# Row numbers loaded ahead, more row tiles, and the feed-forward residual by transposes, in a one-core audio tower block

## The chip, the cores and the metric

The kernel runs on one core of one Trainium2 chip. Its metric is the device time of one launch in microseconds (us). The core has TensorE (PE, with a row of its own for weight loads, PEld), VectorE (DVE), ScalarE (ACT), GpSimd (POOL) and SyncE (SP). SP issues most of the transfers. Each engine works through its own list in order, and the lists are tied together by semaphores.

## The reference

The input is eight sequences of 375 rows of 128 numbers. Three layers follow each other; the last two are added to what came in.

```python
# token layer: three convolutions, norm, feed-forward, norm, max over 3 rows
y = layer_norm(conv(silu(conv3(silu(conv(x))))) + x, g_conv, b_conv)
ff = gelu(y @ w_ff1.T + b_ff1) @ w_ff2.T + b_ff2
h = max_over_3_rows(layer_norm(ff + y, g_ff, b_ff))          # 373 rows are left
# attention layer
xn = layernorm(h)
h = h + softmax((xn @ Wq + bq) * scale @ (xn @ Wk + bk).T) @ xn
# mixture of eight experts, two of them for each row
xn = layernorm(h)
top_w, top_idx = top_k(softmax(relu(xn @ gw1 + gb1) @ gw2 + gb2), 2)
h = h + sum over e of combine[:, e] * (gelu(xn @ we1[e] + be1[e]) @ we2[e] + be2[e])
```

All of it is in 32-bit floats.

## The kernel before

Each engine's work is a list of pieces written out by hand, such as `a6.3` or `T.12` (a name and a number); a loop in each engine's function walks through its list and emits the instructions of each piece. The lists PE_ORDER, DVE_ORDER, ACT_ORDER, POOL_ORDER and SP_ORDER therefore set the order of everything.

**Token layer and attention.** They go sequence by sequence. The piece a6 (lines 1069 to 1077) makes the second feed-forward product and its residual for one sequence, in three tiles of 125 rows: for each tile a product of the hidden layer `f1` with the weights (line 1073), and into the same sums a product of `y_t` with the identity matrix (line 1075), which adds y turned back to rows. VectorE takes the norm's statistics from these sums.

**Experts, dense and sparse.** Three sequences (0, 6, 7) go through all eight experts: pieces D1 and D2 on PE, lines 1179 and 1186. The other five are sparse. VectorE finds each row's two experts and its place (rk, line 899). GpSimd scatters the rows, 30 indirect transfers (scat, line 541), into a DRAM table `xs` with one region for each expert. From the counts VectorE makes the table `tab_x` (line 948): the first rows of 29 further blocks.

**The blocks.** `xs` is worked off in 37 blocks of 128 rows. For block n: SP loads the rows into a tile `blk_x` (piece lx, lines 426 to 436) and, for the 29 last blocks, the weights into one of seven tiles `blk_w` (piece lw, lines 437 to 445). PE transposes the rows (T, line 1195), ScalarE or VectorE copies them out, PE makes the first product (L1, line 1202), ScalarE its gelu, PE the second product (L2, line 1211), VectorE adds the bias into `yblk` (yv, line 953), and GpSimd scatters the rows to `ys` (so, line 546), by the row numbers that lie in the last column of `blk_x`. At the end SP reads `ys` back (yl) and VectorE adds up (fin).

Blocks 0 to 7 lie at fixed rows; for the others SP reads the row from `tab_x` into a register just ahead of the load:

```python
wait_so(sp, n - SLOTS)
row = CAP * n if n < E else sp.value_load(tab_x[0:1, n - E:n - E + 1], ...)
row_of_block[n] = row
sp.dma_start(blk_x[i][:], xs[bass.ds(row, BLK), :]...).then_inc(s_bx[i], 16)
```

There are ten `blk_x` tiles (SLOTS), and one semaphore for each; a load waits until the scatter of the block ten before has landed (`wait_so`, line 351). The first load waits for all 30 scatters to xs (line 429). PE's list places dense pieces D1 and D2 between the pieces T, L1 and L2 of the blocks. `w` are products without use that PE runs early on.

Of the kernel before, what the change touches and what calls it, by code (L numbers as in the profile page):

```python
# [5 lines left out]
B, T, D = 8, 375, 128  # L6
# [4 lines left out]
E, H = 8, 256  # L11
NJ = 3
P = T // NJ
# [27 lines left out]
BLK = 128  # L41
NT = BLK // 128
# [4 lines left out]
CAP = 2048  # L47
assert MOST < CAP // BLK
ROWS_X = E * CAP
KMAX = MOST - 1  # L50
WROW = 2 * H + HC + D
XW = D + 1
SLOTS = 10
WSLOTS = 7
YBUF = 6
YG = 3
# [65 lines left out]
so.23 so.24 so.25 so.26 so.27 so.28 so.29 so.30 so.31 so.32 so.33 so.34 so.35 so.36  # L122
"""
SP_ORDER = """
c4.1 c4.2 c4.3 c4.4 c4.5 lx.0 lx.1 lx.2 lx.3 lx.4 lx.5 lx.6 lx.7 lx.8 lw.8 lx.9 lw.9 lx.10 lw.10 lx.11 lw.11
lx.12 lx.13 lw.12 lx.14 lw.13 lw.14 lx.15 lx.16 lw.15 lx.17 lw.16 lx.18 lw.17 lx.19 lx.20 lw.18 lw.19 lw.20
lx.21 lx.22 lw.21 lw.22 lx.23 lx.24 lw.23 lx.25 lw.24 lw.25 lx.26 lx.27 lx.28 lw.26 lw.27 lw.28 lx.29 lx.30
lw.29 lx.31 lw.30 lx.32 lw.31 lx.33 lw.32 lx.34 lw.33 lx.35 lw.34 od.0 lx.36 lw.35 lw.36 yl.0 yl.1 yl.2 yl.3
out.0 od.1 out.1 yl.4 out.2 out.3 out.4 od.2
"""  # L130


# [9 lines left out]
def pieces(order):  # L142
    for word in order.split():
        name, n = word.split(":")[0].split(".")
        yield name, int(n)
# [25 lines left out]
def audio_tower(nc, x, xt, wc, wm, we, wf1, wf2, wq, wk, gw1, gw2, b64, b128, b_rows, gb2, we1, we2, be2, out):  # L171
# [3 lines left out]
    with ExitStack() as ctx:  # L175
# [3 lines left out]
        def sem(name):  # L179
            return ctx.enter_context(nc.semaphore(name))  # L180


        xs = nc.dram_tensor("xs", (ROWS_X, XW), fp32).ap()
# [11 lines left out]
        wf2_p = sb("wf2_p", [128, 2, D])  # L195
# [17 lines left out]
        ident = sb("ident", [128, 128])  # L213
# [13 lines left out]
        y_t = xt_sb  # L227
        f1 = sb("f1", [128, 2, T])
# [48 lines left out]
        tab_x = sb("tab_x", [1, NDYN], i32)  # L277

        blk_x = [sb(f"blk_x{i}", [128, NT, XW]) for i in range(SLOTS)]
# [46 lines left out]
        s_scat = sem("s_scat")  # L326
        s_yl = [sem(f"s_yl{i}") for i in range(YG)]
        s_out = sem("s_out")
        s_bx = [sem(f"s_bx{i}") for i in range(SLOTS)]
        s_bw = [sem(f"s_bw{i}") for i in range(WSLOTS)]  # L330
        s_so = [sem(f"s_so{i}") for i in range(YBUF)]

        def wait(eng, name, value):
            if value > 0:
                eng.wait_ge(S[name], value)
# [47 lines left out]
        @block.sync  # L383
        def _(sp):
            def load_xt(q):
                sp.dma_start(xt_sb[:, 2 * q:2 * q + 2, :], xt[:, 2 * q:2 * q + 2, :]).then_inc(s_xt[q], 16)


            sp.dma_start(wc_p[:], wc).then_inc(S["wc"], 16)
            load_xt(0)  # L390
            for s in range(2):
                sp.dma_start(we_d[HALF[s], :], we).then_inc(S["we"], 16)
            load_x(sp, 0)
            load_xt(1)
            sp.dma_start(rows6[:], b_rows[:, 0:6 * D].rearrange("o (r d) -> (o r) d", d=D)).then_inc(S["rows6"], 16)
            sp.dma_start(wf1_p[:], wf1).then_inc(S["wmid"], 16)
            for s in range(2):
                sp.dma_start(wf2_p[HALF[s], s, :], wf2).then_inc(S["wmid"], 16)
            load_x(sp, 1)
            for q in range(2, Q):  # L400
                load_xt(q)
                load_x(sp, q)
            sp.dma_start(gw1_p[:], gw1).then_inc(S["wt"], 16)
            for s in range(2):
                sp.dma_start(gw2_p[HALF[s], s, :], gw2).then_inc(S["wt"], 16)
            sp.dma_start(gb2_sb[:], gb2.broadcast_to([P, NJ * E])).then_inc(S["wt"], 16)
            sp.dma_start(w_all[:, :, 0:H], we1.rearrange("e p h -> p e h")).then_inc(S["wt"], 16)
            for c in range(HC):
                sp.dma_start(w_all[:, :, H + c * D:H + (c + 1) * D],
                             we2[:, c * 128:(c + 1) * 128, :].rearrange("e p d -> p e d")).then_inc(S["wt"], 16)  # L410
            sp.dma_start(w_all[:, :, 2 * H + HC:WROW], be2.unsqueeze(0).broadcast_to([128, E, D])).then_inc(S["wt"], 16)
            sp.dma_start(be2_sb[:], be2).then_inc(S["wt"], 16)
            sp.wait_ge(S["blank"], 2)
            sp.dma_start(xs.rearrange("(q p r) d -> p q (r d)", p=128, r=RI),
                         blank[:].rearrange("p r d -> p (r d)").unsqueeze(1).broadcast_to([128, PER // RI, RI * XW]))\
                .then_inc(s_blank, 16)
            row_of_block = {}
            for name, n in pieces(SP_ORDER):
                if name == "c4":
                    k = SPARSE.index(n)  # L420
                    wait_nth(sp, "xn4", n)
                    if k >= 2:
                        sp.wait_ge(s_copy[k % 2], 32 * (k // 2))
                    for lo, hi in SPLIT:
                        sp.dma_start(rows_x[lo:hi, k, 1, :, 0:D], rows_x[lo:hi, k, 0, :, 0:D]).then_inc(s_copy[k % 2], 16)
                if name == "lx":
                    i = n % SLOTS
                    if n == 0:
                        sp.wait_ge(s_scat, 16 * NI * NS)
                    if n == E:  # L430
                        wait(sp, "tab", 1)
                    wait_so(sp, n - SLOTS)
                    row = CAP * n if n < E else sp.value_load(tab_x[0:1, n - E:n - E + 1], min_val=0, max_val=ROWS_X - BLK)  # L433
                    row_of_block[n] = row
                    sp.dma_start(blk_x[i][:], xs[bass.ds(row, BLK), :].rearrange("(p t) d -> p t d", t=NT))\  # L435
                        .then_inc(s_bx[i], 16)
                if name == "lw":
                    k = n - E
                    if k == 0:
                        wait(sp, "tab", 1)  # L440
                        sp.wait_ge(S["be1"], 1)
                    if k >= WSLOTS:
                        wait(sp, "yv", n + 1 - WSLOTS)
                    sp.dma_start(blk_w[k % WSLOTS][:], w_all[:, bass.ds(row_of_block[n] // CAP, 1), :].rearrange("p o d -> p (o d)"))\  # L444
                        .then_inc(s_bw[k % WSLOTS], 16)
                if name == "yl":
                    if n == 0:
                        for m in range(NB - YBUF, NB):
                            wait_so(sp, m)
                    if n >= YG:  # L450
                        wait(sp, "ob", n - YG + 1)
                    for lo, hi in SPLIT:
                        sp.dma_start(yg[lo:hi, n % YG, :, :],
                                     ys[2 * T * n:2 * T * (n + 1), :]
                                     .rearrange("(s p j) d -> p s (j d)", s=2, j=NJ)[lo:hi]).then_inc(s_yl[n % YG], 16)
                if name in ("out", "od"):
                    if name == "out":
                        wait(sp, "ob", n + 1)
                        b = SPARSE[n]
                    else:  # L460
                        wait(sp, "da", E * (n + 1))
                        b = DENSE[n]
                    for lo, hi in ((0, SPLIT[0][1]), (SPLIT[0][1], P - 1)):
                        sp.dma_start(out[b, 0:TP - 1, :].rearrange("(p j) d -> p (j d)", j=NJ)[lo:hi],
                                     h2[lo:hi, b, :]).then_inc(s_out, 16)
                    sp.dma_start(out[b, TP - 1:TP, :], h2[P - 1:P, b, 0:D]).then_inc(s_out, 16)
            sp.wait_ge(s_out, 48 * B)
# [505 lines left out]
        def _(pe):  # L973
# [18 lines left out]
            for name, n in pieces(PE_ORDER):  # L992
                b, s = n // 2, n % 2
                if name == "w":

                    f = claim(name, n)
# [72 lines left out]
                if name == "a6":  # L1069
                    wait(pe, "f1", b + 1)  # L1070
                    f = claim(name, n, nth("n2", n))
                    for j in range(NJ):
                        pe.matmul(f[0:P, j * D:(j + 1) * D], f1[:, b % 2, j * P:(j + 1) * P], wf2_p[:, s, :],  # L1073
                                  start=True, stop=False)
                        last = pe.matmul(f[0:P, j * D:(j + 1) * D], y_t[:, n, j * P:(j + 1) * P], ident[:],  # L1075
                                         start=False, stop=True)
                    last.then_inc(S["a6"], 1)
                if name == "a7":
# [110 lines left out]
                    last.then_inc(S["D2"], 1)  # L1189
                if name == "T":  # L1190
                    i = n % SLOTS
                    pe.wait_ge(s_bx[i], 16 * (n // SLOTS + 1))
                    f = claim(name, n, nth("xT", n))
                    for t in range(NT):
                        last = pe.transpose(f[:, t * 128:(t + 1) * 128], blk_x[i][:, t, 0:D], ident[:])  # L1195
                    last.then_inc(S["T"], 1)
# [61 lines left out]
```

## Time and profile before

| | us |
|---|---|
| median of 3 runs | 234.21 (232.6 to 235.28) |
| profiled execution, its own time | 232.6 |
| its span | 230.6 |
| PE busy in the span | 213.5 |
| VectorE busy | 149.8 |
| ScalarE busy | 137.5 |
| GpSimd busy | 119.9 |

The span runs from the first to the last instruction of the profiled execution; 2.0 us of its time lie around it. Busy time of PE holds the modelled ends of pipelined matmuls, so a full PE need not be at its peak. The matrix products of 32-bit floats appear as two instructions each, transposes as one.

### The profile page before, as it was taken

The numbers are of one execution on the slowest core, as the hardware profiler recorded it, in microseconds if no ns is written. First come the engines' busy times: TensorE is split into PE (matmuls) and PEld (weight loads), VectorE is DVE, ScalarE is ACT, GpSimd is POOL, SyncE is SP. The second block draws the span as 40 slices with busy tenths as digits, with TensorE's granted clock in tenths as the row PEclk, the third lists the DMA queues.
The fourth block names the chain that finished last, engine by engine and source line by source line (L and its number), as shares of the span: only waits on it lengthen the run. The fifth ranks groups of instructions, "written<-read, shape, count | busy, mean of one in ns | idle before, by whom it ended". The sixth has DMA issues, their size and how long they took to land.

```text
span 230.6 us, 5449 instructions
## 1 busy us (share of the span) xinstructions
PE 213.5 (93%) x1587; PEld 172.0 (75%) x1587; DVE 149.8 (65%) x680; ACT 137.5 (60%) x311; POOL 119.9 (52%) x171
## 2 busy tenths in 40 slices
PE   6898899999999998999899969999999699999993
PEld 4574679679678845786768947978998578889873
DVE  1069699998889968988679484762272121344995
ACT  2124997998987988547676016884446446444250
POOL 7536466625522378778767760665455444562000
PEclk9999999999999999999999999999999999999999
DMA  5999999920010111113111114556676577642762
GB/s 129 245 250 301 333 402 406 400 100 3 0 33 3 35 33 46 48 25 94 48 37 43 46 42 127 190 194 233 200 266 214 194 250 240 209 141 84 222 189 74
DMA packets 27295, 35.33 MB, mean 153 GB/s; under 512 B 5387, under 2 KB 20036, under 8 KB 27267
## 3 DMA queue, kind: packets, MB, share of 16 engines
q1 hardware_dynamic: 23137, 30.79, 41.3%
q0 software_dynamic: 3680, 4.04, 6.6%
q8 instruction: 13, 0.21, 0.4%
q10 hardware_dynamic: 450, 0.16, 0.3%
q14 instruction: 15, 0.12, 0.2%
HBM read 10.61 MB, written 14.34 MB: 108 GB/s over the span
## 4 chain that ended last, share of the span: by engine, by line
PE 53%; SPq 13%; POOL 11%; issue 10%; DVE 5%; DMA 5%; ACT 2%; DVEq 0%; POOLq 0%; ACTq 0%
POOL xs L541 10%; PE PS L1179 6%; PE PS L1121 5%; PE PS L1103 5%; PE PS L1186 5%; SPq L433 5%; SPq L444 5%; PE PS L986 4%; PE PS L1202 3%; SPq L435 3%; PE PS L1211 3%; PE PS L998 3%; PE PS L1073 2%; PE PS L1075 2%; PE PS L1110 2%
## 5 line engine op out<-in xcount | busy, mean ns | idle before, releaser
L546 POOL DMA_INDIRECT ys<-yblk,blk_x x37 | 36.0, 973 | 36.3 <-DVE yblk L953 29.0
L517 POOL TENSOR_TENSOR rstd<-mv,mhalf 125x3 f32<-125x3 f32 x32 | 27.8, 874 | 36.6 <-DVE mv L696 36.4
L541 POOL DMA_INDIRECT xs<-rows_x,pos_x x30 | 36.2, 1206 | 10.5 <-issue 9.2
L659 ACT ACTIVATE gd<-PS,bias 128x373 f32<-128x373 f32 x48 | 27.0, 573 | 21.8 <-PE PS L1179 18.3
L1179 PE MATMUL PS<-xt_sb,w_all 128*128 128x373 f32 x96 | 37.6, 485 | 1.3 <-ACT xt_sb L639 0.7
L1186 PEld LDWEIGHTS PS<-w_all,gd 128*125 128x125 f32 x288 | 33.6, 187 | 3.7 <-ACT gd L659 1.3
L1186 PE MATMUL PS<-w_all,gd 128*125 128x128 f32 x288 | 34.6, 273 | 0.8 <-ACT gd L659 0.8
L670 ACT ACTIVATE gb_t<-PS,blk_w 128x128 f32<-128x128 f32 x58 | 18.2, 368 | 22.5 <-PE PS L1211 12.3
L953 DVE TENSOR_TENSOR yblk<-PS,blk_w 128x128 f32<-128x128 f32 x29 | 8.4, 290 | 28.1 <-PE PS L1211 27.9
L927 DVE SCALAR_TENSOR_TENSOR x_sb<-PS,comb,x_sb 125x128 f32<-125x128 f32 x72 | 20.7, 344 | 4.2 <-PE PS L1186 3.5
L1179 PEld LDWEIGHTS PS<-xt_sb,w_all 128*128 128x128 f32 x96 | 15.2, 190 | 4.9 <-issue 1.4
L1103 PE MATMUL PS<-xn_t,q_t 128*125 128x373 f32 x48 | 18.8, 492 | 0.0
L1121 PEld LDWEIGHTS PS<-xn,prob_t 125*125 125x125 f32 (+1 forms) x144 | 16.7, 187 | 2.0 <-issue 1.8
L1121 PE MATMUL PS<-xn,prob_t 125*125 125x129 f32 (+1 forms) x144 | 17.3, 274 | 0.7 <-ACT prob_t L635 0.6
L1211 PE MATMUL PS<-blk_w,gb_t 128*128 128x128 f32 x116 | 17.9, 278 | 0.0
L1211 PEld LDWEIGHTS PS<-blk_w,gb_t 128*128 128x128 f32 x116 | 15.8, 191 | 2.7 <-ACT gb_t L670 0.7
L1202 PE MATMUL PS<-xb_t,blk_w 128*128 128x128 f32 x116 | 17.5, 277 | 0.2 <-issue 0.2
L1202 PEld LDWEIGHTS PS<-xb_t,blk_w 128*128 128x128 f32 x116 | 15.2, 191 | 1.8 <-issue 0.5
L828 DVE TENSOR_REDUCE nmax<-PS 125x1 f32<-125x373 f32 x24 | 12.6, 540 | 3.6 <-PE PS L1103 3.5
L629 ACT ACTIVATE prob<-PS,nmax 125x373 f32<-125x373 f32 x24 | 12.6, 578 | 3.2 <-DVE nmax L828 3.0
L998 PEld LDWEIGHTS PS<-ident 128*128 128x128 f32 x58 | 9.3, 239 | 5.2 <-issue 2.6
L1195 PE MATMUL PS<-ident,blk_x 128*128 128x128 f32 x37 | 10.0, 284 | 3.0 <-DMA blk_x<-xs 3.0
(201 smaller groups left out, 424.7 us busy)
## 6 DMA issues: line engine op xcount, KB each, us to landing
blk_w<-w_all SPq DMA_DIRECT2D x29, 321.0 KB, 2.9
xs<-blank SPq DMA_DIRECT2D x1, 8256.0 KB, 25.3
blk_x<-xs SPq DMA_DIRECT2D x37, 64.5 KB, 1.9
yg<-ys SPq DMA_DIRECT2D x5, 336.0 KB
xt_sb<-in_xt SPq DMA_DIRECT2D x4, 375.0 KB, 6.4
x_sb<-in_x SPq DMA_DIRECT2D x4, 336.0 KB
out<-x_sb SPq DMA_DIRECT2D x8, 168.0 KB
w_all<-in_we SPq DMA_DIRECT2D x1, 1024.0 KB
```

Of the source, the lines that this page charges most:

```text
L517: pool.tensor_tensor(rstd[i][:, n % 2, :], mv[i][:, n % 2, :, 1], mhalf[:], ALU.pow)\
L541: pool.indirect_dma_start(xs, bass.IndirectOffsetOnAxis(ap=pos_x[:, b // 2, s, i:i + 1], axis=0), rows_x[:, k, s, j, :], None).then_inc(s_ ...
L546: pool.indirect_dma_start(ys, bass.IndirectOffsetOnAxis(ap=blk_x[n % SLOTS][:, t, D:XW].bitcast(u32), axis=0), yblk[n % YBUF][:, t, :], No ...
L659: act.activation(gd[:, k % GD, c, 0:TP], of("D1", n)[:, 0:TP], ACT.Gelu, bias=bias128[:, 2 + k % E * HC + c:3 + k % E * HC + c]).then_inc( ...
L670: last = act.activation(gb_t[n % 2][:, c, :], of("L1", n)[:, c * BLK:(c + 1) * BLK], ACT.Gelu, bias=w[:, 2 * H + c:2 * H + c + 1])
L927: last = dve.scalar_tensor_tensor(flat(h2[:, b, :])[j], flat(of("D2", n)[0:P, :])[j], w[:, j, b % 2, e:e + 1], flat(h2[:, b, :])[j], ALU.m ...
L1103: pe.matmul(f[0:P, 0:TP], q_t[:, s, OFF[j]:OFF[j] + P], xn_t[:, s, :], start=True, stop=True)\
L1121: last = pe.matmul(f[0:P, j * (D + 1):(j + 1) * (D + 1)], prob_t[0:ROWS[c], s, c, OFF[j]:OFF[j] + P], xn3[0:ROWS[c], s, c, :], start=(c == ...
L1179: pe.matmul(f[:, 0:TP], w_all[:, k % E, c * 128:(c + 1) * 128], x32[:, DENSE[k // E], 0:TP], start=True, stop=True).then_inc(S["D1"], 1)
L1186: last = pe.matmul(f[0:P, j * D:(j + 1) * D], gd[:, n % GD, c, OFF[j]:OFF[j] + P], w_all[:, n % E, H + c * D:H + (c + 1) * D], start=(c == ...
L1202: last = pe.matmul(f[:, c * BLK:(c + 1) * BLK], w[:, c * 128:(c + 1) * 128], xb_t[n % 2][:], start=True, stop=True)
L1211: last = pe.matmul(f[:, t * D:(t + 1) * D], gb_t[n % 2][:, c, t * 128:(t + 1) * 128], w[:, H + c * D:H + (c + 1) * D], start=(c == 0), sto ...
```

## The change

Three things change. First, SP gets 29 new pieces `rg.8` to `rg.36` ahead of its first block load: each reads one row number of `tab_x` into a register of its own, and the first waits for the table. The loads and the weight loads then use these registers; their order stays. Second, there are 18 `blk_x` tiles in place of ten, so that a load waits for the row scatter 18 blocks back; the semaphores of the loads stay ten (LOADS), and so a load also waits until PE has transposed the block ten before it. Third, in a6 the residual comes first, as a transpose into the sums, and the product with the hidden layer is added to it.

```diff
-SLOTS = 10
+SLOTS = 18
+LOADS = 10
...
 SP_ORDER = """
-c4.1 c4.2 c4.3 c4.4 c4.5 lx.0 lx.1 lx.2 ...
+c4.1 c4.2 c4.3 c4.4 c4.5 rg.8 rg.9 ... rg.35 rg.36 lx.0 lx.1 lx.2 ...
...
-        s_bx = [sem(f"s_bx{i}") for i in range(SLOTS)]
+        s_bx = [sem(f"s_bx{i}") for i in range(LOADS)]
...
-            row_of_block = {}
+            row_of_block = {n: CAP * n for n in range(E)}
             for name, n in pieces(SP_ORDER):
+                if name == "rg":
+                    if n == E:
+                        wait(sp, "tab", 1)
+                    row_of_block[n] = sp.value_load(tab_x[0:1, n - E:n - E + 1], min_val=0, max_val=ROWS_X - BLK)
...
-                    if n == E:
-                        wait(sp, "tab", 1)
+                    wait(sp, "T", n - LOADS + 1)
                     wait_so(sp, n - SLOTS)
-                    row = CAP * n if n < E else sp.value_load(tab_x[0:1, n - E:n - E + 1], min_val=0, max_val=ROWS_X - BLK)
-                    row_of_block[n] = row
-                    sp.dma_start(blk_x[i][:], xs[bass.ds(row, BLK), :].rearrange("(p t) d -> p t d", t=NT))\
-                        .then_inc(s_bx[i], 16)
+                    sp.dma_start(blk_x[i][:], xs[bass.ds(row_of_block[n], BLK), :].rearrange("(p t) d -> p t d", t=NT))\
+                        .then_inc(s_bx[n % LOADS], 16)
...
-                        pe.matmul(f[0:P, j * D:(j + 1) * D], f1[:, b % 2, j * P:(j + 1) * P], wf2_p[:, s, :],
-                                  start=True, stop=False)
-                        last = pe.matmul(f[0:P, j * D:(j + 1) * D], y_t[:, n, j * P:(j + 1) * P], ident[:],
+                        pe.matmul(f[0:P, j * D:(j + 1) * D], y_t[:, n, j * P:(j + 1) * P], ident[:], start=True, stop=False,
+                                  is_transpose=True)
+                        last = pe.matmul(f[0:P, j * D:(j + 1) * D], f1[:, b % 2, j * P:(j + 1) * P], wf2_p[:, s, :],
                                          start=False, stop=True)
...
-                    pe.wait_ge(s_bx[i], 16 * (n // SLOTS + 1))
+                    pe.wait_ge(s_bx[n % LOADS], 16 * (n // LOADS + 1))
```

SP's list around the first dynamic block, before (`rows_x<-rows_x` is the copy of c4.5, `ISA` a register instruction):

```order
L425 DMA rows_x<-rows_x 13x3x128
L435 DMA blk_x<-xs 128x129 [waits s_scat]
L435 DMA blk_x<-xs 128x129 x7
L433 TENSOR_LOAD tab_x [waits s_tab]
L433 ISA x2
L435 ISA
L435 DMA blk_x<-xs 128x129
L444 ISA [waits s_be1,s_tab]
L444 DMA blk_w<-w_all 128x642
```

The same place in the changed kernel (its line numbers differ a little: 419 is the register read, 433 the load, 441 the weights):

```order
L426 DMA rows_x<-rows_x 13x3x128
L419 TENSOR_LOAD tab_x [waits s_tab]
L419 ISA x2
L419 TENSOR_LOAD tab_x
L419 ISA x2
L433 DMA blk_x<-xs 128x129 [waits s_scat]
L433 DMA blk_x<-xs 128x129 x7
L433 ISA
L433 DMA blk_x<-xs 128x129
L441 ISA [waits s_be1]
L441 DMA blk_w<-w_all 128x642
```

The pair of read and `ISA x2` stands there 29 times in a row; two are shown. The reads have moved from in between the block loads to ahead of all of them, the eight loads at fixed rows among these.

PE's list at a6, before (`f` is the hidden layer, `xt_sb` holds y):

```order
L1073 MATMUL PS<-wf_p,f 125x128
L1075 MATMUL PS<-ident,xt_sb 125x128
L1073 MATMUL PS<-wf_p,f 125x128
L1075 MATMUL PS<-ident,xt_sb 125x128
L1073 MATMUL PS<-wf_p,f 125x128
```

and in the changed kernel:

```order
L1070 MATMUL PS<-ident,xt_sb 125x128
L1072 MATMUL PS<-wf_p,f 125x128
L1070 MATMUL PS<-ident,xt_sb 125x128
L1072 MATMUL PS<-wf_p,f 125x128
L1070 MATMUL PS<-ident,xt_sb 125x128
```

The two have changed places within each tile; the rows do not say that the first is now a transpose. Nothing else moved on PE.

## Rows read from the trace of the kernel before

**Rows 1.** The page's first part: busy us, share of the span, instructions.
```profile
PE 213.5 (93%) x1587; PEld 172.0 (75%) x1587; DVE 149.8 (65%) x680; ACT 137.5 (60%) x311; POOL 119.9 (52%) x171
```
**Rows 2.** Table by stage: stretch, length, busy time by engine, clock, DMA share, GB/s.
```profile
38.00:60.00 22.00, 21.98 (x154) 17.51 (x153) 20.36 (x92) 20.12 (x42) 11.53 (x24) 1.00 0.45 175
...
137.00:207.00 70.00, 66.15 (x482) 57.16 (x483) 27.56 (x118) 38.55 (x118) 34.10 (x36) 1.00 0.61 203
```
**Rows 3.** Chain of waits, 25 to 80 us: start us, length us, what.
```profile
25.47 0.22 PE PS L1075 x2
...
38.98 0.32 PE PS L986 x3
...
78.91 0.22 PE PS L1075 x2
```
**Rows 4.** Timeline of SP, 130 to 195 us: start us, length us, engine, line, what, count.
```profile
137.08 5.12 SPq L435 DMA_DIRECT2D blk_x<-xs  x9
...
192.62 0.35 SPq L435 DMA_DIRECT2D blk_x<-xs  x1
...
194.40 0.35 SPq L435 DMA_DIRECT2D blk_x<-xs  x1
```
**Rows 5.** Chain of waits, 176 to 192 us.
```profile
179.55 1.99 DMA blk_x<-xs
...
186.25 0.53 SPq L433
...
187.08 0.05 SPq L435
...
188.32 0.27 SPq L433
...
188.88 0.04 SPq L435
```
**Rows 6.** PE's idle time before the block transposes: page's groups, then the waits.
```profile
L1195 PE MATMUL PS<-ident,blk_x 128*128 128x128 f32 x37 | 10.0, 284 | 3.0 <-DMA blk_x<-xs 3.0
...
PEld PS L1195 <- DMA blk_x<-xs: 5.0, 8, 1.4
```
**Rows 7.** Waits of SP's queue: who for whom, us in total, times, longest.
```profile
SPq L435 <- DMA xs<-rows_x,pos_x: 30.8, 1, 30.8
SPq L433 <- DMA ys<-yblk,blk_x: 1.7, 2, 1.4
```
**Rows 8.** Instructions of the row table and its reads: ns min/median/max, first and last start.
```profile
L948 DVE TENSOR_SCALAR tab_x<-adj x1: 172/172/172, 126.1 to 126.1; 1x29 int32<-1x29 f32 x1
...
L433 SPq TENSOR_LOAD <-tab_x x29: 262/307/737, 140.8 to 199.1; - x29
L433 SPq FUSED_REGOPS  x29: 152/156/189, 141.4 to 199.6; - x29
L433 SPq SEQ_ASSERT  x29: 18/18/37, 141.6 to 199.8; - x29
```
**Rows 9.** Timeline of PE, 132 to 160 us, at the first block transpose.
```profile
139.16 0.27 PE L1195 MATMUL PS<-ident,blk_x 128*128 128x128 f32 x1
```
**Rows 10.** PE's last matmuls (timeline), and the table by stage at the end.
```profile
224.24 2.79 PE L1186 MATMUL PS<-w_all,gd 128*125 128x128 f32 x24
...
229.00:230.00 1.00, 0.00 (x0) 0.00 (x0) 0.00 (x0) 0.00 (x0) 0.00 (x0) 1.00 0.53 162
230.00:231.00 1.00, 0.00 (x0) 0.00 (x0) 0.00 (x0) 0.00 (x0) 0.00 (x0) 0.65 0.00 0
```
**Rows 11.** Timeline of PE, 2 to 17 us.
```profile
2.04 2.48 PE L998 MATMUL PS<-ident 128*128 128x128 f32 x10 [2.04 <-DVE comb_t L710]
...
8.84 2.20 PE L1015 MATMUL PS<-hc,wm_d 64*64 64x192 f32 x24 [0.96 <-issue]
10.97 1.56 PE L998 MATMUL PS<-ident 128*128 128x128 f32 x8
...
15.74 1.21 PE L1015 MATMUL PS<-hc,wm_d 64*64 64x192 f32 x24
```

More of the change, by code:

```diff
@@ L124 @@
 SP_ORDER = """
[L125 to L129, printed above, removed]
+c4.1 c4.2 c4.3 c4.4 c4.5 rg.8 rg.9 rg.10 rg.11 rg.12 rg.13 rg.14 rg.15 rg.16 rg.17 rg.18 rg.19 rg.20 rg.21 rg.22 rg.23 rg.24 rg.25 rg.26 rg.27 rg.28 rg.29 rg.30 rg.31 rg.32 rg.33 rg.34 rg.35 rg.36 lx.0 lx.1 lx.2 lx.3 lx.4 lx.5 lx.6 lx.7 lx.8 lw.8 lx.9 lw.9 lx.10 lw.10 lx.11 lw.11 lx.12 lx.13 lw.12 lx.14 lw.13 lw.14 lx.15 lx.16 lw.15 lx.17 lw.16 lx.18 lw.17 lx.19 lx.20 lw.18 lw.19 lw.20 lx.21 lx.22 lw.21 lw.22 lx.23 lx.24 lw.23 lx.25 lw.24 lw.25 lx.26 lx.27 lx.28 lw.26 lw.27 lw.28 lx.29 lx.30 lw.29 lx.31 lw.30 lx.32 lw.31 lx.33 lw.32 lx.34 lw.33 lx.35 lw.34 od.0 lx.36 lw.35 lw.36 yl.0 yl.1 yl.2 yl.3 out.0 od.1 out.1 yl.4 out.2 out.3 out.4 od.2
 """
@@ L439, in _ @@
                     if k == 0:
-                        wait(sp, "tab", 1)
                         sp.wait_ge(S["be1"], 1)
```

## The prediction

> **What bounds the kernel now.** I read the page's first part, a table by stage, then the chain of waits stage by stage, and last the sync engine's (SP's) own rows. TensorE (PE) is the busiest engine of the whole [rows 1], and by stage it is nearly full from 38 us on, 66.15 of 70 us in the stage of the sparse blocks, at a granted clock of 1.00 [rows 2]. So a step gains what it takes off PE's own work, or off a wait in which PE stands idle, and no more. Two places matter.
>
> From 25 to 79 us the chain of waits runs almost only through PE, and each residual product of the feed-forward block stands on it: 0.22 us for two pieces, first at 25.47, last at 78.91, 24 such pairs [rows 3]. From 137 us on, the sparse blocks run. There the chain runs through SP, because SP reads each block's row number, then issues the load, then the weights [rows 4, 5]. That does not make SP worth what the chain gives it. PE has dense work in between, and stands idle before the block transposes for only 3.0 us by its own row and 5.0 us by the row of its weight loads [rows 6].
>
> **The residual by transposes.** Before, one product was two pieces of 0.109 us (0.22 for two). A transpose of the same size is one piece: three of them take 0.32 us, 0.107 each [rows 3]. The change keeps the product with the hidden layer and replaces 24 pairs by 24 transposes, in the same place: 24 x (0.22 - 0.107) = 2.6 us less on PE. The trace holds no transpose that opens a sum, so the bounds are 2.6 (the stretch is PE's) and 0 (VectorE and ScalarE set the pace instead). I take 2.0, near the upper end, since the chain names PE at all 24 places but goes through ScalarE and VectorE in between. Nothing else is queued differently: PE's order is kept, and the wait for the hidden layer stands ahead of both pieces as it did. The scatters of GpSimd and the table of row numbers hang on this stretch and move forward with it.
>
> The rows make a transposed piece half the price of a product. The Trainium skill (TensorE: Matmul & The Clock Gate, section Terms) says that transpose mode is four times faster for FP32. By that the saving would be 3.9 us, an estimate; the transposes of this trace at 0.107 do not agree with it, and I go by them.
>
> **The row numbers, loaded ahead.** Before, each of 29 dynamic block loads had a register read, a register instruction and a check ahead of it on SP. From a read's start at 188.32 to the first instruction that stays with the load, at 188.88, is 0.56 us; this goes [rows 5]. From 192.62 to 194.40 a pair of loads takes 1.78 us of SP [rows 4]; it falls to 1.2 us. 29 pairs then need 35 us of SP, in a stage in which PE is busy for 66.15 [rows 2]. SP runs ahead until a free slot holds it. The two new holds are light: a load waits for the transpose ten blocks back, which PE has long done, and for the row scatter eighteen back instead of ten, so the 1.7 us that SP spent on that wait [rows 7] go too. The weights still wait for the output seven blocks back. So the waits before the transposes go: between 3.0 and 5.0 us, I take 4.0, the middle, since PE's row counts the drain of its pipeline as busy and the weight row counts loads that would have been early.
>
> **What it costs at the front.** All 29 reads now stand ahead of the first block load in SP's queue, eight static loads among those behind them that need no table at all. Can they be covered? SP stood waiting 30.8 us for the scatters before the first load at 137.08 [rows 4, 7], but the table of row numbers is written at 126.1 us and takes 0.17 [rows 8]. That leaves 10.8 us of cover, from 126.3 to 137.1. The list needs 29 x 0.56 = 16.2 us. It ends at 142.5, and the first load goes out 5.4 us late. Before, the first block transpose ran at 139.16, 2.1 us after the load's issue [rows 9]; this fits the 1.99 us that later loads take to land [rows 5]. So it now starts at 144.6. PE runs its list in order: the dense products behind that transpose cannot pass it. The whole 5.4 us is idle PE, and nothing covers it. An earlier table moves both ends of this alike.
>
> The price of one read is the term I am least sure of. The 29 reads took 0.262 to 0.737 us, median 0.307 [rows 8]. The fast ones stand where loads and weights alternate, the slow ones where several DMAs of SP went out just before. In the new list no DMA of SP is in front, so I take the fast kind. Bounds: 0.43 each, the least of the three instructions without gaps (12.5 us, the first load 1.7 us late), and 0.83, a slow read (186.25 to 187.08 [rows 5]; 24 us, 13 us late).
>
> **And the clock.** In no row of before does PE stand idle for 5.4 us between two matmuls. The nearest row is the end: the last matmuls end at 227.0, the granted clock is 1.00 in 229 to 230 and 0.65 in 230 to 231, so it had fallen to half, 1.2 GHz, within that [rows 10]. I expect it to fall in the new gap as well. What it costs is read from the start of the program, where the same 24 matmuls take 2.20 us at 8.84 and 1.21 at 15.74 [rows 11], half speed, though the clock column has no lower value there. PE was at work without a break from 8.84 to 12.5 before it was fast: 3.6 us, of which half is lost, 1.8 us. Bounds: 0 (it does not fall), and half of 2.04 to 12.5, 5.2 us. I take 1.8, since after the gap PE's work is as dense as from 8.84 on.
>
> **The sum.** -2.0 (residual) - 4.0 (waits) + 5.4 (late first load) + 1.8 (clock) = +1.2 us. The profiled execution took 232.6 us, its span 230.6 and 2.0 around it; with the change 233.8. The median of the runs shown is 234.2, 1.6 above that execution, so against it I predict 235.4 us. After the gap nothing new is late: PE's list goes on in its order, and the outputs hang on it.
>
> **The rivals.**
> - *Slower, by the clock.* PE comes back at half clock and stays there as long as at the start: 5.2 in place of 1.8, so +4.6 us, 238.8 us. For it: the first blocks are a chain of transposes, copies and activations that leaves PE gaps. Against it: dense products stand between. It decides when the loss passes 2.9 us. Chance 0.25.
> - *Slower, by the reads.* They take the slow kind's 0.83 each: the first load is 13 us late, +9 us, 243 us. For it: the slowest read alone took 0.737, and the cause is not in the rows. Against: the median is near the fast kind. Chance 0.08.
> - *No change, the clock holds.* -0.6 us, 233.6 us. For it: the waits for blocks of up to 1.4 us left the clock at 1.00 [rows 2, 6]. Against it: the fall at the end [rows 10]. Chance 0.14.
> - *No change, the transposes cost half of what they do elsewhere.* At 0.055 in place of 0.107 [rows 3] they save 24 x (0.22 - 0.055) = 3.9 us, 1.3 more than in the sum: -0.1 us, 234.1 us. For it: they stand among products, not in a row of transposes. Against it: the trace has them at 0.107 in every group of three. Chance 0.03. The rule of the Trainium skill above (TensorE: Matmul & The Clock Gate, section Terms) would have it so.
> - *Faster: the list is hidden.* If consecutive reads overlapped, at 0.30 each, they would need 8.7 us and fit in the 10.8; no gap, no clock: -6.0 us, 228.2 us. Against it: every read of before is followed by an instruction that uses it, and they stand in a row, never two at once. Chance 0.10, with the case that both gains come out at their upper ends and the reads at 0.43.
>
> **The numbers.** My forecast has 0.40; it lies within 1%, close to its edge. About 1% (2.3 us) is what a measurement of this kernel can tell from no change. Of the forecast 0.33 stays within the bound and 0.07 passes it on the slow side. Within 1%: 0.33 + 0.14 + 0.03 = 0.50. Slower: 0.07 + 0.25 + 0.08 = 0.40. Faster: 0.10. The range leaves out the slow reads and the hidden list: 232.8 (held clock, the residual at 2.6) to 240.0 us (the first rival and a little dearer reads).
>
> **What would show it.** A gap of 5 to 6 us on PE before the first block transpose, with SP's register reads in one run from the table's end; 0.55 to 0.60 us from read to read; a granted clock under 1.00 in the stretch behind it; no wait of PE for block loads after the first; the feed-forward pieces at 0.33 in place of 0.44 us, and the first scatter some 2 us before 85. I am wrong if the first block load goes out by 138 (the list is hidden), if PE waits for blocks or weights later all the same, or if the scatters start no earlier.

## The result, and the profile after

The changed kernel is slower: 236.49 us, median of 12 runs (234.66 to 237.76), against 232.58 us for the kernel before in 12 runs (231.24 to 235.28). The ratio is 1.0149, its 95% interval 1.0111 to 1.0187, so 3.5 to 3.9 us by ratio and medians. (The median of 234.2 us shown at first was of three of these runs. All ratios here leave disturbed executions out, so they need not be the quotient of two printed medians.) The profiled execution took 235.01 us, its span 233.2.

Page of the changed kernel, first part (busy us, share of the span, instructions), and the slices of the second part for PE and its clock:

```profile
PE 211.3 (91%) x1563; PEld 169.4 (73%) x1563; DVE 150.5 (65%) x680; ACT 137.5 (59%) x311; POOL 120.0 (51%) x171
...
PE   6897999999999989899999823999999999999993
...
PEclk9999999999999999999999985799999999999999
```

PE has 24 instructions fewer, as the residual promised, and 2.2 us less busy time [rows 1], though a part of that time now runs at half clock. But a hole of one to two slices stands behind the middle, and the granted clock falls with it. The timeline of PE over that place (start us, length us, engine, line, operation, tiles, count, idle time before):

```profile
136.15 0.49 PE L983 MATMUL PS<-ident,xn 125*128 125x125 f32 x3
143.48 0.48 PE L1192 MATMUL PS<-ident,blk_x 128*128 128x128 f32 x1 [6.85 <-DMA blk_x<-xs]
...
145.42 1.06 PE L1199 MATMUL PS<-xb_t,w_all 128*128 128x128 f32 x4
...
149.44 0.61 PE L1199 MATMUL PS<-xb_t,w_all 128*128 128x128 f32 x4
```

PE stands 6.85 us before the first block transpose, where before it stood not at all [rows 9]. The same four matmuls then take 1.06 us at 145.42 and 0.61 at 149.44. By stretch (length, busy time by engine, granted clock, DMA share, GB/s):

```profile
130.00:137.00 7.00, 4.69 (x30) 3.20 (x28) 6.09 (x26) 1.05 (x2) 3.89 (x4) 1.00 0.12 29
137.00:143.00 6.00, 0.00 (x0) 0.00 (x0) 0.00 (x0) 0.00 (x0) 0.00 (x0) 0.64 0.04 11
143.00:149.00 6.00, 5.52 (x19) 3.36 (x20) 0.29 (x1) 2.02 (x6) 0.00 (x0) 0.51 0.61 173
149.00:160.00 11.00, 11.00 (x87) 9.87 (x86) 7.31 (x45) 9.76 (x27) 6.42 (x7) 1.00 0.75 242
```

The clock is 1.00 until PE goes idle, at its lower level (1.2 GHz) through 143 to 149 though PE is nearly full there, and back at 2.4 GHz from 149 on.

What SP does in the hole stands in the chain of waits from 123 us (start, length, what; only some of the reads are shown), and the first load in SP's timeline:

```profile
123.45 0.18 DVE tab_x L945
123.65 0.95 SPq L419
...
124.95 0.28 SPq L419
...
128.45 0.63 SPq L419
...
129.37 0.27 SPq L419
...
135.11 0.27 SPq L419
...
135.66 0.26 SPq L419
...
141.09 0.28 SPq L419
141.65 1.79 DMA blk_x<-xs
```
```profile
141.65 4.27 SPq L433 DMA_DIRECT2D blk_x<-xs  x9
```

The reads run from the table's end to 141.65 without a pause: 18.0 us for 29, or 0.62 each. The first takes 1.30 to the next read, most 0.55 (135.11 to 135.66), a few 0.7 to 1.0 (128.45 to 129.37). Later waits for blocks are gone: of PE's idle time before the block transposes the one wait is nearly all that is left (page, then the waits from 136 to 207 us: in total, times, longest), where before the weight loads had eight of them [rows 6].

```profile
L1192 PE MATMUL PS<-ident,blk_x 128*128 128x128 f32 x37 | 10.2, 294 | 6.8 <-DMA blk_x<-xs 6.8
```
```profile
PEld PS L1192 <- DMA blk_x<-xs: 7.4, 2, 7.1
PE PS L1192 <- DMA blk_x<-xs: 6.8, 1, 6.8
```

**Four points of every trace.** To see where the time lies I cut each execution at the first a6 piece on PE, the first scatter, the first block transpose (T.0) and PE's last group of 24 matmuls. Before (PE, then GpSimd; the other two are in [rows 9, 10]):

```profile
25.02 0.45 PE L1073 MATMUL PS<-wf_p,f 128*125 128x128 f32 x2 [0.94 <-ACT f L604]
```
```profile
85.01 1.32 POOL L541 DMA_INDIRECT xs<-rows_x,pos_x  x1 [0.79 <-issue]
```

and after:

```profile
22.64 0.34 PE L1070 MATMUL PS<-ident,xt_sb 128*125 128x128 f32 x1 [0.94 <-ACT f L601]
...
226.89 2.79 PE L1183 MATMUL PS<-w_all,gd 128*125 128x128 f32 x24
```
```profile
82.33 1.32 POOL L538 DMA_INDIRECT xs<-rows_x,pos_x  x1 [0.79 <-issue]
```

| us | first a6 at | a6 to scatter | scatter to T.0 | T.0 to last group |
|---|---|---|---|---|
| before | 25.02 | 59.99 | 54.15 | 85.08 |
| changed | 22.64 | 59.69 | 61.15 | 83.41 |
| e1 residual only | 24.06 | 59.71 | 54.16 | 86.12 |
| e2 tiles, reads in place | 23.95 | 59.66 | 54.15 | 83.92 |
| e3 60 products in the gap | 23.95 | 59.66 | 67.53 | 80.81 |
| e4 split list | 24.18 | 59.69 | 55.82 | 81.15 |
| e5 28 products in the gap | 24.07 | 59.69 | 63.20 | 80.92 |
| e6 split list, ten tiles | 23.73 | 59.69 | 54.38 | 81.08 |
| e7 split list, no transposes | 24.12 | 59.98 | 54.14 | 81.04 |
| e8 23 reads ahead | 24.51 | 59.69 | 58.09 | 83.57 |
| e9 reads behind the fixed loads | 23.30 | 59.65 | 54.15 | 95.64 |

From the first a6 to the last group the change adds 59.69 + 61.15 + 83.41 - 59.99 - 54.15 - 85.08 = 5.03 us: -0.30, +7.00 and -1.67. The profiled executions differ by only 2.4, since the changed one reached a6 2.38 us sooner. No kernel here changes anything ahead of a6, and the others reach it between 23.3 and 24.5: that is the scatter of executions, not a gain.

My theory from this: the list makes the first load 7 us late and the half clock costs some 2.5 more; the waits gave about 4 back; the residual's gain is taken by the next wait. The rivals: the late part is the price of 18 tiles or of the residual; the clock costs nothing and the loss behind T.0 is late weights.

### The profile page after: what moved, and what is told of

It is laid out like the page before. It is cut to its first block, busy times and chain, and to the rows that moved or that the text cites. A ratio compares the mean times of both kernels' runs of the same rounds, so it can differ in the third digit from the quotient of the medians.

```text
span 233.2 us, 5419 instructions
## 1 busy us (share of the span) xinstructions
PE 211.3 (91%) x1563; PEld 169.4 (73%) x1563; DVE 150.5 (65%) x680; ACT 137.5 (59%) x311; POOL 120.0 (51%) x171
## 4 chain that ended last, share of the span: by engine, by line
PE 61%; DVE 11%; SPq 8%; DMA 6%; issue 6%; ACT 3%; POOL 1%; DVEq 0%; POOLq 0%; ACTq 0%
PE PS L1176 9%; PE PS L1199 7%; PE PS L1208 7%; PE PS L1100 7%; SPq L419 6%; PE PS L1118 6%; PE PS L1183 5%; PE PS L983 4%; PE PS L1107 3%; PE PS L1095 2%; DMA rows<-in_b_rows 2%; DMA yg<-ys 2%; PE PS L1192 2%; PE PS L1133 2%; DVE x_sb L924 2%
## 5 line engine op out<-in xcount | busy, mean ns | idle before, releaser
L538 POOL DMA_INDIRECT xs<-rows_x,pos_x x30 | 36.2, 1206 | 10.5 <-issue 9.2
L1176 PE MATMUL PS<-xt_sb,w_all 128*128 128x373 f32 x96 | 38.4, 494 | 1.3 <-ACT xt_sb L636 0.7
L1199 PE MATMUL PS<-xb_t,blk_w 128*128 128x128 f32 x116 | 17.4, 277 | 0.0
L811 DVE COPY xb_t<-PS 128x128 f32<-128x128 f32 x17 | 4.9, 288 | 18.0 <-PE PS L1199 15.6
L1199 PEld LDWEIGHTS PS<-xb_t,blk_w 128*128 128x128 f32 x116 | 15.2, 191 | 1.4 <-issue 0.5
```

Source lines behind the costliest of these rows:

```text
L538: pool.indirect_dma_start(xs, bass.IndirectOffsetOnAxis(ap=pos_x[:, b // 2, s, i:i + 1], axis=0), rows_x[:, k, s, j, :], None).then_inc(s_ ...
L1176: pe.matmul(f[:, 0:TP], w_all[:, k % E, c * 128:(c + 1) * 128], x32[:, DENSE[k // E], 0:TP], start=True, stop=True).then_inc(S["D1"], 1)
L1199: last = pe.matmul(f[:, c * BLK:(c + 1) * BLK], w[:, c * 128:(c + 1) * 128], xb_t[n % 2][:], start=True, stop=True)
```

## The experiments

**e1: the residual alone.** The kernel before, with only a6 changed.

```diff
-  pe.matmul(f[...], f1[...], wf2_p[:, s, :], start=True, stop=False)
-  last = pe.matmul(f[...], y_t[...], ident[:], start=False, stop=True)
+  pe.matmul(f[...], y_t[...], ident[:], start=True, stop=False, is_transpose=True)
+  last = pe.matmul(f[...], f1[...], wf2_p[:, s, :], start=False, stop=True)
```

> The kernel before with the residual by transposes and nothing else. Theory (three separate effects: the residual moves everything behind it forward by 2.7 us, the quicker SP takes 4 us of waits, the list in front costs 7 us of stall and 2.6 us of half clock): the scatters start 2.7 us earlier, at 82.4 us, and the time falls by 2.7 us to about 229.9. Rival (the residual's gain is lost again in the stage of the sparse blocks, since SP sets its pace): the scatters start earlier, but the time falls by less than 1 us, 231.6 to 232.6.

Measured: 233.17 us, ratio 1.0026 (0.9969 to 1.0082): no change that can be told, and not the 2.7 us of the theory. PE's timeline at the second a6:

```profile
33.88 0.92 PE L1087 MATMUL PS<-ident,h_t 128*125 128x128 f32 x6 [0.30 <-DVE h_t L754]
34.63 0.27 PE L1073 MATMUL PS<-ident,xt_sb 128*125 128x128 f32 x1
34.74 0.38 PE L1075 MATMUL PS<-wf_p,f 128*125 128x128 f32 x2
34.96 0.27 PE L1073 MATMUL PS<-ident,xt_sb 128*125 128x128 f32 x1
```

From one tile to the next (34.63 to 34.96) it is 0.33 us, 0.44 before: the pieces save their 24 x 0.11 = 2.6 us. But idle time stands where there was none. The table by stage from the first a6 to the first scatter, of e1 and then of the kernel before:

```profile
24.06:83.77 59.71, 57.91 (x436) 44.62 (x438) 53.11 (x254) 52.91 (x112) 27.44 (x54) 1.00 0.46 166
```
```profile
25.00:85.00 60.00, 59.51 (x460) 46.99 (x462) 52.42 (x254) 52.91 (x112) 27.21 (x53) 1.00 0.43 159
```

PE is busy 1.6 us less, but idle 1.8 in place of 0.5. What it waits for in e1 in that stretch (before had the first row's wait alone):

```profile
PE PS L1073 <- ACT f L604: 0.9, 1, 0.9
PE PS L1053 <- ACT hc L579: 0.5, 1, 0.5
PE PS L986 <- DVE xn L702: 0.4, 1, 0.4
PE PS L1087 <- DVE h_t L754: 0.3, 1, 0.3
```

Three new waits, 1.2 us, for ScalarE and VectorE: in these places PE comes early and one of them does not. What is left is 0.3 us. Of the 2.3 us that are missing the three waits show 1.2; the rest stands in no wait row. Busy time fell by 1.6 and not by 2.6, and as it holds the modelled ends of matmuls, it can hide short waits.

The rival, a gain lost in the stage of the sparse blocks, is not quite out: behind T.0, e1 takes 86.12 us where the kernel before took 85.08, with longer waits for blocks. These are one execution each. The gain was small ahead of that stage already.

**e2: 18 tiles and the residual, the reads in their old places.**

```diff
-c4.5 rg.8 rg.9 ... rg.36 lx.0
+c4.5 lx.0
...
+    if n >= E:
+        row_of_block[n] = sp.value_load(tab_x[0:1, n - E:n - E + 1], ...)
```

> The changed kernel with the row numbers read just ahead of each load, as before; 18 tiles and the residual by transposes stay. Theory (the waits of PE for block loads come from SP's reads): they stay at about 3.5 us, and the time is that of the residual alone less at most 0.5 us, 229.4 to 229.9. Rival (they come from the tile that a load had to wait for): they vanish, and the time is 225.9 to 226.5. In both the first block transpose stands where its rows land, with no gap and no fall of the clock.

Measured: 230.61 us, ratio 0.988 (0.9768 to 0.9992). T.0 comes 54.15 us after the first scatter, just as before: neither tiles nor residual make it late, the list does. PE's waits for blocks, 136 to 207 us:

```profile
PEld PS L1200 <- DMA blk_x<-xs: 3.9, 7, 1.2
PE PS L1200 <- DMA blk_x<-xs: 2.4, 4, 1.0
```

Fewer than before [rows 6], but there, as the theory had it; the rival's 225.9 to 226.5 us is out. With ten tiles (e1) they were 5.9 and 3.9 us.

**e3 and e5: the gap filled.** The changed kernel, with products of the identity that nobody uses just ahead of T.0, so that PE does not idle. Each is two matmuls in 32-bit floats, so the 60 of e3 took longer than the gap; e5 repeats it with 28.

```diff
-... h1.7:5 T.0:4 ...
+... h1.7:5 w.9:4 T.0:4 ...
-WARM = (5, 3, 4, 5, 1, 5, 2, 3, 1)
+WARM = (5, 3, 4, 5, 1, 5, 2, 3, 1, 60)     # e5: 28
```

> The changed kernel with 60 matmuls of the identity, whose result is not used, on PE ahead of the first block transpose. Theory: they fill 6.5 of the 7 us in which PE stood, the clock stays at 1.00, the first transpose starts at 143.5 as it did, and the time falls by the 2.6 us that the half clock cost, to about 233.9. Rival (the slow start behind the gap is the chain of copies and activations, not the clock): the time stays at 236.5 within 0.5.

> The changed kernel with 28 products of the identity, whose result is not used, on PE ahead of the first block transpose; each product of 32-bit floats is two matmuls, so they take 6.1 us and end before the rows land. Theory (the slow start behind the gap is the half clock): the first transpose starts as it did without them, from there to the last matmul PE takes 83.3 us in place of 85.9, and the time is 2.6 us under the changed kernel's 236.5. Rival (the start is slow for the chain of copies): 85.9 us, and 236.5.

Measured: e3 240.11 us, ratio 1.0266 (1.0165 to 1.0367), since T.0 is late by the overlong filling; e5 235.4 us, 1.0108 (1.0047 to 1.017). Both times missed their forecast of about 233.9: e5 is only 1.1 us under the changed kernel. The clock's part is what both have behind T.0. Timeline of PE in e5, and its table there:

```profile
139.60 6.42 PE L995 MATMUL PS<-ident 128*128 128x128 f32 x56
146.96 0.33 PE L1192 MATMUL PS<-ident,blk_x 128*128 128x128 f32 x1 [0.94 <-DMA blk_x<-xs]
...
148.00 0.62 PE L1199 MATMUL PS<-xb_t,w_all 128*128 128x128 f32 x4
```
```profile
143.00:149.00 6.00, 5.06 (x40) 4.19 (x40) 0.28 (x1) 1.63 (x6) 0.00 (x0) 1.00 0.28 68
```

The clock holds at 1.00, the four matmuls at L1199 take 0.62 at once, and from T.0 to the last group it is 80.92 (e3: 80.81) in place of 83.41. The lists of SP and PE are otherwise the changed kernel's. In e5 T.0 stands 1.97 us behind the first load (144.99), in the changed kernel 1.83, so the loads have hardly more of a head start. So 2.5 us is the price of the half clock, and not of late weights.

The time of e5 does not show all of it, because in its profiled execution T.0 comes 2.05 us later behind the first scatter than in the changed kernel. Of this, 1.69 lies between the first and the last scatter, where the clock fell early (see e4).

**e4: the list split.** 18 tiles and the residual as in the change; 16 reads stay ahead of the first load, 4 go behind the eighth, the last 9 one behind each of the first nine weight loads.

```diff
-rg.8 ... rg.36 lx.0 ... lx.7 lx.8 lw.8 lx.9 lw.9 ...
+rg.8 ... rg.23 lx.0 ... lx.7 rg.24 rg.25 rg.26 rg.27 lx.8 lw.8 rg.28 lx.9 lw.9 rg.29 ...
```

> The changed kernel with 16 of the 29 reads ahead of the first load, four behind the eight static loads and nine spread one by one behind the first weight loads. Theory: 16 reads take about 10 us and end before the scatters have landed, so the first load goes out at 134.4, PE has no gap there, the clock stays at 1.00, both gains stay: 232.6 - 2.7 - 4 = 225.9. Rival (the stall only moves: with the reads back among the loads PE waits for blocks as before): 229 to 230.

Measured: 228.17 us, ratio 0.9714 (0.9622 to 0.9806): faster than both kernels, though 2.3 us over the theory, which counted the residual at 2.7. The waits for blocks are gone but for one row of the weight loads. The last scatter on GpSimd and then the first load on SP:

```profile
PEld PS L1197 <- DMA blk_x<-xs: 0.6, 2, 0.4
```
```profile
134.40 1.19 POOL L543 DMA_INDIRECT xs<-rows_x,pos_x  x1 [0.30 <-issue]
```
```profile
137.82 6.46 SPq L438 DMA_DIRECT2D blk_x<-xs  x9
```

From the one to the other it is 3.4 us; before it is 3.2 (133.88 to 137.08), in the changed kernel 10.5 (131.19 to 141.65). Sixteen reads fit under the scatters but for 0.2 us.

T.0 to the last group is 81.15 us, 3.9 under before. From the scatter to T.0 it is 55.82, 1.67 more than before, and for another reason. The table at 87 to 93 us of e4, then of the changed kernel:

```profile
87.00:93.00 6.00, 5.43 (x20) 4.03 (x21) 3.69 (x32) 3.66 (x10) 4.73 (x4) 0.72 0.18 45
```
```profile
87.00:93.00 6.00, 6.00 (x43) 4.88 (x41) 5.05 (x23) 3.85 (x9) 4.78 (x5) 1.00 0.18 45
```

In this one execution the clock fell early in a stretch that the edit does not touch; e5's profile has the same (0.72), and e6 and e7, with the same lists, do not. PE had stood 1.15 us for ScalarE just ahead, but it did so in e2 as well, where the clock held. The same place in e4, then in e2:

```profile
87.57 1.03 PE L1100 MATMUL PS<-xn_t,nqk 128*128 128x373 f32 x2 [1.15 <-ACT xn_t L620]
```
```profile
87.31 0.86 PE L1103 MATMUL PS<-xn_t,nqk 128*128 128x373 f32 x2 [1.15 <-ACT xn_t L623]
```

**e6 and e7: what of e4 is needed.** e6 is e4 with ten `blk_x` tiles; e7 is e4 with the residual as a product again.

```diff
-SLOTS = 18
+SLOTS = 10        # e6; e7 keeps 18 and undoes a6 as e1's diff read backwards
```

> The split list of reads with ten row tiles in place of 18. Theory (tiles and reads share the waits: with 18 tiles and reads in between, 3.2 us of waits were left, with ten and reads in between 4.0 to 5.5, with 18 and the reads taken out 0.3): 1 to 2 us of waits for blocks come back, so 229 to 230 against the 228.2 of the split list. Rival (the reads alone made them): no waits, within 0.5 us of the split list.

> The split list with 18 tiles, and the residual as a product, as before. Theory after the runs so far (the transposes free 2.6 us of PE, but the scatters, and with them the row table and the first block, come only 0.5 us earlier, counted from the first feed-forward piece): from that piece to the first scatter 60.0 us in place of 59.5, and the time 0.5 us over the split list's. Rival (the chain of waits of the kernel before was right, all of it is PE's): 62.1 us, and 2.6 us over.

Measured: e6 227.58 us, ratio 0.9791 (0.9714 to 0.9868), so the theory's 229 to 230 did not come, and the rival is nearer (0.6 us under the split list); e7 228.53 us, 0.986 (0.978 to 0.9939), as its theory had it. Behind T.0 all three agree (81.15, 81.08, 81.04). Waits for blocks of e6 (in e7 they are shorter still):

```profile
PEld PS L1197 <- DMA blk_x<-xs: 1.1, 3, 0.6
```

So with the reads out of the way ten tiles do as well as 18, and the residual is worth 59.98 - 59.69 = 0.3 us, as between e1 and before. Nearly all the gain is the reads', though no run has the split list without the other two changes.

**e8 and e9: the gap shorter and longer.** One execution each. e8 has 23 reads ahead of the first load and six spread behind weight loads; e9 has all 29 behind the eight fixed loads.

```diff
-rg.8 ... rg.36 lx.0 ... lx.7 lx.8 lw.8 lx.9 ...
+rg.8 ... rg.30 lx.0 ... lx.7 lx.8 lw.8 rg.31 lx.9 lw.9 rg.32 ...     # e8
+lx.0 ... lx.7 rg.8 ... rg.36 lx.8 lw.8 lx.9 ...                      # e9
```

> The changed kernel with 23 of the 29 reads ahead of the first load, the other six one by one behind the first weight loads. Theory (each read costs 0.6 us of SP, and 10.8 us of them are covered): the first load goes out 14.2 us after the row table, 3.4 us later than the scatters allow, and PE stands about that long before the first block transpose. If the clock falls there, it falls for less than in the changed kernel: from the first block transpose to the last matmul 83.5 to 85 us. Rival (the stall has another cause, such as the list's presence as a whole): 6 to 7 us of stall as with 29.

> The changed kernel with all 29 reads behind the eight loads at fixed rows. Theory: the first block transpose comes as in the kernel before, 2 us after the first load, and no gap is there; but the ninth load now goes out 3.8 + 17 us after the first, where its transpose was due 9.6 us after the first one, so PE stands some 9 us there instead, and the time is over the changed kernel's. Rival (eight blocks and dense products are cover enough): no gap over 2 us, 226 to 228 us.

Measured: e8 233.97 us beside 233.29 for the kernel before; e9 240.86. The gap of e8 is as its theory had it (3.8 us for 3.4), but the clock's price is no smaller; that of e9 came where it was expected, with 12.3 us in place of 9. The gaps on PE, e8 at T.0 and e9 at the ninth block's transpose:

```profile
142.29 0.47 PE L1197 MATMUL PS<-ident,blk_x 128*128 128x128 f32 x1 [3.78 <-DMA blk_x<-xs]
```
```profile
157.69 0.47 PE L1197 MATMUL PS<-ident,blk_x 128*128 128x128 f32 x1 [12.28 <-DMA blk_x<-xs]
```

and the clock in and behind them, e8, then e9:

```profile
137.00:143.00 6.00, 1.90 (x7) 1.30 (x8) 1.63 (x6) 0.38 (x3) 0.00 (x0) 0.85 0.15 36
143.00:149.00 6.00, 6.00 (x27) 3.95 (x26) 0.58 (x2) 2.61 (x9) 0.00 (x0) 0.58 0.61 184
```
```profile
149.00:157.60 8.60, 0.00 (x0) 0.00 (x0) 0.00 (x0) 0.00 (x0) 0.00 (x0) 0.53 0.03 8
157.60:163.00 5.40, 5.31 (x21) 4.74 (x22) 2.79 (x27) 1.41 (x5) 1.73 (x2) 0.50 0.77 251
```

Against the mean of e3, e5, e6 and e7 behind T.0 (80.96), e8 is 2.6 us longer with its gap ahead of T.0; e9 is 14.7 longer, of which 12.3 is the gap itself, so 2.4. So the half clock cost 2.4 to 2.6 us behind gaps of 3.8, 6.9 and 12.3 us, the first and the last from one execution each. In e9 the list hides under nothing: SP has it behind the loads, PE has little to do without block eight, and the gap is the longest of all. The place of a list decides, not whether it stands ahead of loads.

## Why the prediction was right or wrong

The median came out at 236.5 us, inside the range (232.8 to 240.0) and 1.1 above the forecast of 235.4. The likeliest case, within 1% of before, did not hold: the change is slower by 1.5%, a case that had 0.40.

That the figure came so near is in part luck. The forecast was added to a median of 234.2 us for the kernel before, of three runs; 12 runs put it at 232.6. As a difference, +1.2 us was forecast and +3.5 to +3.9 measured. This is nearer the +4.6 of the rival "slower, by the clock", but not for its reason, since the half clock cost 2.5 us and not 5.2.

The mechanism was the one forecast at the front of the blocks; three of its four terms were too friendly, and the residual's rested on a reading that did not hold.

| term, us | forecast | measured | from |
|---|---|---|---|
| residual | -2.0 | -0.3 | a6 to scatter, e1 and e7 as well |
| late first load | +5.4 | +7.0 | scatter to T.0 |
| waits for blocks gone | -4.0 | -4.1 | T.0 to last group, e3, e5, e6, e7 against before |
| half clock | +1.8 | +2.5 | the same four against the changed kernel |
| sum | +1.2 | +5.1 | 5.03 between the two traces |

- **The residual: the step that failed.** I took 2.0 of 2.6 because the chain of waits names PE at all 24 places. The pieces did shrink, to 0.33 us a tile, but the lower bound, 0, was much nearer. The stage's row hinted at it: VectorE 20.36 and ScalarE 20.12 busy of 22 us [rows 2]. Two further engines at 92%, each needing PE's sums and giving PE its next operand, leave little room; a chain names who was last, not by how little. That these two set the pace is read from their shares and from the waits of e1; no run changed their work. That the first scatter stood 2.7 us earlier in the changed trace looks like the gain forecast, but 2.4 of it was there at the first a6 already. The prediction's own sign of being wrong, scatters that start no earlier, was missed by only 0.3 us. (The product 24 x (0.22 - 0.107) comes to 2.7 and not 2.6, and the range's lower end by its own terms to 233.0; nothing hangs on either.)
- **The price of a transpose** held: 0.11 us beside 0.22 for the product (34.63 to 34.74 to 34.96 in e1). The Trainium skill (TensorE: Matmul & The Clock Gate, section Terms) has transpose mode four times faster for FP32; these rows show twice.
- **The late load** was right in kind and in its cover: SP's list is the wait, and the table comes 41.1 us after the first scatter in both traces. The term mis-sized is the list's length, 18.0 us in place of 16.2. I took one read at 0.56 us for all; most are 0.55, but the first costs 1.30 and some of the others 0.7 to 1.0. Those stand in the list's part up to 133.5. In e9, where all scatters to xs had landed before the list, no read took over 0.492 us and the starts of the first and the last are 16.3 us apart, 0.58 each, so the traffic of that time may be the cause; this was not tested by itself. The tile's row of e9 (ns min, median, max; first and last start):

```profile
L424 SPq TENSOR_LOAD <-tab_x x29: 261/268/492, 138.8 to 155.1; - x29
```

- **The waits gone** were right, in size as well: 4.1, near the middle between PE's row and the weight loads' row [rows 6]. In e4, e6 and e7 nothing took their place. The size hangs on one execution of the kernel before, 85.08 behind T.0; e1, with the same loads, took 86.12, by which it would be 5.2.
- **The clock** fell as forecast, and its cost was taken from the wrong end. I took half of the stretch that PE worked without a break at the start of the program, 1.8; the price is 2.5, between that and the rival's 5.2. The rival in which the clock holds is out by the row 143 to 149 (0.51). The Trainium skill (TensorE: Matmul & The Clock Gate, Part 1) says that half rate is the default and that activity releases it; the traces agree, with 0.64 in the idle stretch, 0.51 behind it, and 1.00 in e5 at the same place with PE kept at work.
- **What stays open.** The cut between the four points gives 5.0 us, the medians of 12 runs differ by 3.9. Executions differ by up to 2.4 us ahead of a6 alone, and in some the clock falls at 87 us. The mean granted clock of an execution tells something of those that were not profiled: in all 12 of the changed kernel it is 0.971 to 0.985, under e4's, so the fall behind the gap is no matter of one execution. In e4 it was 0.992 in the two that took 228.97 and 228.76 us and 1.00 in those of 227.58 and 226.76, 1.7 us apart in the mean, as much as the early fall cost in its trace. How much of the 3.9 or the 5.0 such things make stays open.

## What to carry to other kernels

Reads pulled out of a loop into a list are free only as far as the list fits under a wait that stands there anyway: count them, times the spacing of the slow ones too, against the time from their input to that wait's end, and put the rest where the queue is ahead again; here the split of e4 turned +1.5% into -2.9%. A gap in TensorE's work ahead of its busiest stage costs more than its length, here 2.5 us more. And before a cut of one engine's work is booked, read the other engines' share of the same stage: here, with two of them at 92%, 0.3 us of 2.6 was left.

## What the runs showed of the hardware

- The half clock behind a gap cost about the same, 2.4 to 2.6 us, after gaps of 3.8, 6.9 and 12.3 us: in these three the length of the gap made no difference to it.
- The clock can fall without such a gap: 0.72 in 87 to 93 us of e4 and e5, behind a wait of PE of 1.15 us; 1.00 in e2 behind the same wait and with the same work. In e4 the stretch from the scatter to T.0 was 1.67 us longer for it.
- A register read by SP is not one price: 0.26 to 0.95 us for the same instruction in one list, the first the dearest.
